# Layer 1 of a decoder: the next pair's projection, rotation and first scores placed inside the present pair's work

## What was changed

The projection to queries and keys of the next pair goes into four of the 8 attention steps, through bank 3. The rotation of its first half goes between the two halves' attention rows, that of its second half among the first two expert steps. Its value projections stand behind the attention loop, its head transposes behind expert steps 3 to 10, one group each, all through bank 3. The first scores of the first half stand behind expert step 13, those of the second half behind the last expert step, ahead of the last output transposes. Combine, norm and row transposes now belong to the pair two ahead. The first pair's own preparation, and the second pair's combine, norm and transposes, stand ahead of the loop; the loop runs over two pairs, and two are written out behind it. The rotation's scratch now shares a buffer with the exponentials, and each step loop begins with a small ScalarE copy ahead of the first exponentials.

```diff
-        xn, xnT = sb2("xn_b", [P, TB, D]), sb2("xnT_b", [P, DT * S])
-        qk, turned = sb2("qk", [P, TB, 512]), sb2("turned", [P, TB, 512])
+        xn, xnT, nextT = sb2("xn_b", [P, TB, D]), sb2("xnT_b", [P, DT * S]), sb2("nextT", [P, DT * S])
+        qk, work = sb2("qk", [P, TB, 512]), sb2("work", [P, TB, 512])
...
         rest, keptT = [x[:, 0:W1 + W0] for x in shared], [x[:, W1 + W0:2 * (W1 + W0)] for x in shared]
-        exps, kept = sb2("exps", [P, W1 + W0]), sb2("kept", [P, W1 + W0])
+        exps, kept = sb2("exps", [P, SPAN[-1][0] + SPAN[-1][1]]), sb2("kept", [P, W1 + W0])
+
...
+        TURN_AT, LATER_AT = (3, 7), (12, 14)
...
+            for h in range(2):
+                gather((1, h))
+            for h in range(2):
+                power(var, rstd, N4["var"]((1, h)), N4["rstd"].sem, (1, h))
+            finish(pool, [idle_gr])
+            with pool.Fori(0, PAIRS - 2) as i:
+                body(i, True)
+            for i in range(PAIRS - 2, PAIRS):
                 body(i, False)
-            body(PAIRS - 1, True)
...
-                    if gr > 0:
+                    if gr == 0:
+
+                        act.activation(idle_s[:, h:h + 1], nmax[h][:, 0:1], ACT.Copy)
...
-                    if n_step < 2:
-                        act.wait_ge(*v_psum(b))
-                        for t in range(TB):
-                            copy(vals[h][:, t, :, 0:RD], bank[h][3][:, t * D:(t + 1) * D].rearrange("p (a c) -> p a c", c=RD), v_r.sem)
                     if n_step >= 2:
                         turned_out(*steps[n_step - 2])
+                        if has_after and 3 <= n_step < 7:
+                            qk_out(after[(n_step - 3) % 2], (n_step - 3) // 2, 3)
                         heads_out(*steps[n_step - 2])
...
+                if has_after:
+                    vals_out(after[0])
+                for b in B:
+                    h = b[1]
+                    if h and has_after:
+                        vals_out(after[1])
...
+                    for k in range(2):
+                        if has_after and TURN_AT[k] <= n < TURN_AT[k] + NG:
+                            qkT_out(after[k], n - TURN_AT[k], 3)
+                        if has_later and n == LATER_AT[k]:
+                            rows_out(later[k], 3)
...
+            def queries_keys(b, t, o):
+
+                h = b[1]
+                if t == 0:
                     pe.wait_ge(*N4["xts"](b))
...
+                    last = pe.matmul(bank[h][o][:, :], nextT[h][:, k * S + t * P:k * S + (t + 1) * P], g["qkv_w"][:, k, 0:512],
+                                     start=(k == 0), stop=(k == DT - 1))
+                last.then_inc(qk_psum.sems[h], 1)
...
+                h = b[1]
+                for t in range(TB):
+                    for k in range(DT):
+                        last = pe.matmul(bank[h][3][:, t * D:(t + 1) * D], nextT[h][:, k * S + t * P:k * S + (t + 1) * P],
+                                         g["qkv_w"][:, k, 512:768], start=(k == 0), stop=(k == DT - 1))
+                last.then_inc(v_psum.sems[h], 1)
...
+            def turn_heads_in(b, gr, k):
+
+                h = b[1]
+                if gr == 0:
                     pe.wait_ge(*rope_r(b))
...
+                for q in range(2):
+                    for t in range(TB):
+                        last = pe.transpose(bank[h][k][:, q * S + t * P:q * S + (t + 1) * P],
+                                            roped[h][:, t, q * RH + gr * GH:q * RH + (gr + 1) * GH, :].rearrange("p a c -> p (a c)"),
+                                            identf[:, :])
+                last.then_inc(qkT_psum.sems[h], 1)
...
                     pe.wait_ge(*kT_r(b, 3 * gr + 3))
                     if gr == 0:
                         pe.wait_ge(*v_r(b))
+
+                        pe.wait_ge(*y_r(b, 0))
+                        if has_after:
+                            pe.wait_ge(*N4["xts"](after[h]))
                     else:
 
                         pe.wait_ge(*av_r(b, gr))
+                        if has_after and gr in (1, 2):
...
                         scores(b, gr + 1)
+                    if has_after and gr in (1, 2):
+
+                        pe.wait_ge(*av_r(b, gr))
+                        queries_keys(after[h], gr - 1, 3)
                     if 1 <= n_step < len(steps) - 1:
                         heads_back(*steps[n_step - 1])
...
                 turn_heads(B[0])
                 weighted(*steps[-1])
+                if has_after:
+                    pe.wait_ge(*av_r(B[0]))
+                    values(after[0])
                 heads_back(*steps[-1])
                 out_projection(B[0])
                 turn_heads(B[1])
                 out_projection(B[1])
+                if has_after:
...
                 turn_normed(N5, B[1], 2)
                 in_projection(B[1])
                 turn_normed(N6, B[0], 0)
-                for e, h in EXPERTS:
+                for n, (e, h) in enumerate(EXPERTS):
                     if (e, h) == EXPERTS[2]:
                         turn_normed(N6, B[1], 0)
...
                     expert(B[h], e)
                     if e == 0:
                         gate_logits(B[h])
+                    for k in range(2):
+                        if has_after and TURN_AT[k] <= n < TURN_AT[k] + NG:
+                            gr = n - TURN_AT[k]
+                            if gr == 0:
+
+                                pe.wait_ge(*gl_r(B[k]))
+                            else:
+                                pe.wait_ge(*qkT_r(after[k], gr))
+                            turn_heads_in(after[k], gr, 3)
+                        if has_later and n == LATER_AT[k]:
+                            pe.wait_ge(*qkT_r(after[k]))
+                            turn_rows(later[k], 3)
+                    if has_after and n == 13:
+
+                        pe.wait_ge(*e_r(B[0]))
+                        scores(after[0], 0)
+                if has_later:
+                    pe.wait_ge(*N4["xts"](later[0]))
                 turn_back(B[0])
-                if not last_turn:
+                if has_after:
                     pe.wait_ge(*e_r(B[1]))
-                    turn_rows(after[1])
+                    scores(after[1], 0)
+                if has_later:
+                    pe.wait_ge(*N4["xts"](later[1]))
                 turn_back(B[1])
 
             for h in range(2):
-                turn_rows((0, h))
-            with pe.Fori(0, PAIRS - 1) as i:
-                body(i, False)
-            body(PAIRS - 1, True)
+                turn_rows((0, h), 0)
+            for h in range(2):
+                for t in range(TB):
+                    queries_keys((0, h), t, 2 + t)
+            for h in range(2):
+                pe.wait_ge(*qk_r((0, h)))
+                for gr in range(NG):
+                    turn_heads_in((0, h), gr, gr)
+                scores((0, h), 0)
+                values((0, h))
+            for h in range(2):
+                pe.wait_ge(*v_r((0, h)))
+                turn_rows((1, h), 3)
+            with pe.Fori(0, PAIRS - 2) as i:
+                body(i, True, True)
+            body(PAIRS - 2, True, False)
+            body(PAIRS - 1, False, False)
...
 
                 attention_rows(B[0])
+                if has_after:
+                    for t in range(TB):
+                        rope(after[0], t)
...
-                    if not last_turn:
-                        if n in (4, 6):
-                            combine(after[n // 2 - 2])
-                        if n in (8, 9):
-                            first_stats(after[n - 8])
-                        if n in (10, 11):
-                            norm_apply(dve, xt(after[n - 10]), xn, mv, rstd, N4, after[n - 10])
+                    if has_after and n < TB:
+                        rope(after[1], n)
+                    if has_later:
+                        if n in (3, 4):
+                            combine(later[n - 3])
+                        if n in (5, 6):
+                            first_stats(later[n - 5])
+                        if n in (7, 8):
+                            norm_apply(dve, xt(later[n - 7]), xn, mv, rstd, N4, later[n - 7])
                 for b in B:
                     output(b)
                 finish(dve, dve_own)
-                if not last_turn:
+                if has_after:
...
-            with dve.Fori(0, PAIRS - 1) as i:
-                body(i, False)
-            body(PAIRS - 1, True)
+            for h in range(2):
+                for t in range(TB):
+                    rope((0, h), t)
+            finish(dve, [rope_a])
+            for h in range(2):
+                combine((1, h))
+            for h in range(2):
+                first_stats((1, h))
+            for h in range(2):
+                norm_apply(dve, xt((1, h)), xn, mv, rstd, N4, (1, h))
+            finish(dve, early_own)
+            with dve.Fori(0, PAIRS - 2) as i:
+                body(i, True, True)
```

(180 more changed lines are left out.)

1 line of the change is left out of this document (removed).

## What the kernel has to compute

```python
# layer 1 attention (16 heads of 16), x after layer 0
q, k, v = heads(ln(x) @ Wq), heads(ln(x) @ Wk), heads(ln(x) @ Wv)
qh, kt = rotate(q) * w, rotate(k)                  # complex rotation by position
scores = (qh . kt) / sqrt(dh) * exp(log_decay)     # causal
attn = softmax(scores)
vals, _ = top_k(attn, 13); attn = attn * (attn >= vals[..., -1:])
x = x + (attn / attn.sum(-1)) @ v @ Wo
# patches: norm, projection, and a scan over the patches
x = x + (rmsnorm(ln(x)) * g_res) @ W_in.T + b_in + depool
# experts: a gate per batch row from the pooled tokens, all 8 experts computed
gates = softmax(top2(mean(ln(x)) @ gate_w.T + gate_b))
x = x + sum_e gates[b, e] * gelu(ln(x) @ expert_w[e].T + expert_b[e])
```

## Baseline

| what | value |
|---|---|
| time, median of 3 runs | 1229.42 us (1227.15 to 1229.51) |
| profiled execution: its time, its span | 1229.06 us, 1227.4 us |
| PE busy | 992.7 us (81%) |
| PEld busy | 754.3 us (61%) |
| DVE busy | 753.3 us (61%) |
| ACT busy | 464.7 us (38%) |
| POOL busy | 170.7 us (14%) |
| granted TensorE clock, mean | 0.893 of full speed |
| chain that ended last, by engine | DVE 20%, PE 16%, issue 4%, ACT 4% |

### Profiler output for the unedited kernel

One profiled execution on the slowest core, in us unless ns is written; L12 is line 12 of the kernel. 1 busy time (PEld: TensorE's weight loads), 2 busy tenths in 40 slices (PEclk: granted clock), 3 DMA queues, 4 the chain that ended last, 5 costly groups with the idle time before them and its releaser, 6 DMA issues. The chain is left out here.

```text
span 1227.4 us, 21027 instructions
## 1 busy us (share of the span) xinstructions
PE 992.7 (81%) x7352; PEld 754.3 (61%) x7352; DVE 753.3 (61%) x2849; ACT 464.7 (38%) x1269; POOL 170.7 (14%) x238
## 2 busy tenths in 40 slices
PE   2989978987995743999999387788779877898778
PEld 1767767666774542777777265575557554676557
DVE  1446675664765542241341699667976699579964
ACT  0224323322332412422420155364545365455535
POOL 3010122113014021110100320102001110100010
PEclk9989978996996865999999698898879898999889
DMA  8010410012000005436430110001000000000000
GB/s 308 13 31 20 149 41 21 18 34 94 0 1 12 1 4 166 147 96 213 140 98 21 35 36 2 1 14 40 2 1 1 32 24 1 1 18 2 2 1 18
DMA packets 42281, 57.11 MB, mean 47 GB/s; under 512 B 7186, under 2 KB 35393, under 8 KB 41936
## 3 DMA queue, kind: packets, MB, share of 16 engines
q1 hardware_dynamic: 28624, 31.78, 8.3%
q0 software_dynamic: 5248, 14.69, 4.0%
q10 hardware_dynamic: 8320, 9.48, 2.4%
HBM read 45.97 MB, written 11.53 MB: 47 GB/s over the span
## 5 line engine op out<-in xcount | busy, mean ns | idle before, releaser
L1782 PE MATMUL bank<-xnT_b,l_expert_w 128*128 128x256 f32 x512 | 114.7, 381 | 3.7 <-ACT xnT_b L1555 3.7
L1782 PEld LDWEIGHTS bank<-xnT_b,l_expert_w 128*128 128x128 f32 x512 | 95.8, 190 | 16.9 <-ACT xnT_b L1555 4.7
L1738 PE MATMUL bank<-identf,kept 128*128 128x128 f32 x384 | 71.5, 348 | 27.5 <-DVE kept L1908 27.5
L1289 PE MATMUL bank<-w,hid 128*128 128x256 f32 (+1 forms) x384 | 85.5, 381 | 0.0
L1592 ACT ACTIVATE exps<-bank,nmax_b 128x256 f32<-128x256 f32 (+7 forms) x256 | 72.9, 396 | 27.2 <-DVE shared L1895 27.2
L1738 PEld LDWEIGHTS bank<-identf,kept 128*128 128x128 f32 x384 | 57.7, 180 | 38.7 <-DVE kept L1908 38.2
L1289 PEld LDWEIGHTS bank<-w,hid 128*128 128x128 f32 (+1 forms) x384 | 65.2, 172 | 19.4 <-issue 4.2
L1908 DVE SCALAR_TENSOR_TENSOR kept<-bank,top,exps 128x256 f32<-128x256 f32 (+7 forms) x256 | 72.6, 350 | 5.1 <-ACT exps L1592 5.1
L1555 ACT ACTIVATE shared<-bank 128x512 f32<-128x512 f32 x96 | 55.1, 597 | 52.2 <-PE bank L1738 52.2
L1228 ACT ACTIVATE hid<-bank,b 128x320 f32<-128x320 f32 x64 | 33.7, 527 | 106.4 <-PE bank L1270 106.4
L1270 PE MATMUL bank<-rowsT,w 128*128 128x320 f32 x256 | 73.0, 445 | 0.0
(11 more groups left out here) (240 smaller groups left out, 2071.6 us busy)
## 6 DMA issues: line engine op xcount, KB each, us to landing
w<-in_L_ffn_w SPq DMA_DIRECT2D x16, 1024.0 KB, 7.5
src<-in_ctxT SPq DMA_DIRECT2D x8, 512.0 KB, 3.4
patch<-in_ctx POOLq DMA_DIRECT2D x8, 512.0 KB, 6.5
slots<-zeros POOLq DMA_DIRECT2D x8, 320.0 KB, 9.5
l_expert_w<-in_L_ffn_expert_wT ACTq DMA_DIRECT2D x1, 2048.0 KB, 10.5
rows<-slots SPq DMA_DIRECT2D x8, 256.0 KB, 6.1
expert_rows<-outr SPq DMA_DIRECT2D x8, 256.0 KB, 2.2
y_dram<-y SPq DMA_DIRECT2D x8, 256.0 KB, 2.6
```

Source lines behind the costliest of these rows:

```text
L1289: last = pe.matmul(bank[h][t][0:n, 0:D], hid[h][:, j, s0:s0 + n], w2[h][:, j, :], start=(j == 0), stop=(j == FT - 1))
L1738: last = pe.transpose(bank[h][q][:, n * P:(n + 1) * P], kept[h][:, o:o + P], identf[:, :])
L1782: last = pe.matmul(bank[h][e % 3][:, o * S:(o + 1) * S], g["expert_w"][:, k, e * D + o * P:e * D + (o + 1) * P], xnT[h][:, k * S:(k + 1) * ...
```

## A guess before measuring

The prediction took layer 1's attention loop as bound by VectorE and its expert stage by TensorE; 1229.4 - 30 (boundaries) + 33 (11 us a pair with a successor) + 5 (first pair) gave about 1237 us, range 1217 to 1251.

## On the chip

Slower: a run takes 1.8% more time than it did.

The changed kernel takes 1251.49 us (median of 4 runs, 1250.27 to 1251.75), beside 1229.47 us of the kernel before in the same runs: a ratio of 1.0185, with a 95% interval of 1.017 to 1.020. It is 22 us slower. Its profiled execution took 1250.27 us, with a span of 1248.6 us and a mean granted clock of 0.881.

The account below looks back on a forecast made before the run.

Parts of the forecast that it names:

- some 2 us of stalls: In each expert stage, transposes waiting for ScalarE's copy through a single bank: some 2 us, within 8 us added there.
- The work among the experts: Second half's transposes and scores, now where TensorE is the limit: two times 1.91 us plus 2.31 us a stage.
- The boundary: Last gelu to the next loop's first maximum: each of three gives back about 10 us, 30 us in all.
- The stretch from the loop to the experts: Serial stretch after attention: two value projections, 3.49 us each, partly covered by waits, cost 3 us a pair.
- The loop itself: Layer 1's attention loop, bound by VectorE (48.00 of 48 us busy): TensorE (36.63) has room for the projection.
- The first pair's preparation: Ahead of the first loop: nothing to hide under, and the next pair's combine and norm delay its first maximum, 5 us.

## Afterwards

### Why the prediction was wrong

The direction was forecast, slower, and the mechanism was named, a wait for a copy through one bank, but the time was set at 1237 us with a range to 1251, and 1251.5 us were measured. One term was mis-sized, and the low clock that follows from it stood in no term.

- **The step that failed** is "some 2 us of stalls" in each expert stage, for transposes that wait for ScalarE's copy through a single bank. The runs showed no wait at every transpose but one long wait of TensorE, ahead of the second group of transposes: 6.53 us in each of three stages. The low clock behind it adds some 2.5 us more. This wait is the main cause of the measured slowdown, and more than all of it: with the second half's rotation moved behind its gate and the head transposes three expert steps later, the idle time fell from 19.6 to 0.1 us, the mean clock of the expert stages rose from 0.92 or 0.93 to 1.00, and the kernel took 1225.6 us, 25.9 us less than the changed kernel and 2.9 us less than the kernel before.
- **Why it was so long.** The prediction counted waits for ScalarE's copies alone, which take 0.6 us each. It did not follow the copy's engine back: on ScalarE the copy stands behind the gelu of step 3, that behind the gate's exponential, and that behind VectorE, which had been given two tiles of rotation, 2.0 us each, just ahead of the second half's expert gate; the gate came 3.5 us later than before. About half of the wait, 3.5 us, was this late gate; the other half was ScalarE's own order. Each move alone left half of the wait: with the rotation moved alone 3.07 us (1240.3 us in all), with the transposes moved alone 3.49 us (1241.0 us).
- **The low clock** was in no term. After the wait 8 expert matmuls took 3.62 us in place of 1.89, which are the levels of 1.2 and 2.4 GHz; expert matmuls and head transposes of all stages were 7.6 us longer than in the run without the wait. The Trainium skill, "TensorE: Matmul & The Clock Gate", section "What's actually happening", says that TensorE's clock gate has these two levels and that it falls back to the low one when TensorE is idle; the trace agrees (6.53 us idle, then 3.62 us in place of 1.89). Not every wait was followed by it: with the transposes moved alone, 8 expert matmuls of the third pair took 1.89 us right behind a wait of 3.49 us.
- **The work among the experts** was forecast at 6.1 us a stage (two times 1.91 us of transposes and 2.31 us of scores). Without the wait the three stages measured 37.2, 37.2 and 36.3 us, against 30.5 to 30.6 before: 6.4 us more on average. Issuing every head transpose twice made the kernel 8.5 us longer (3.3 us in each of the three stages), so this work is paid at its own length, as TensorE has no gap there.
- **The boundary** was forecast to give back about 30 us in all and gave 30.6 us: 19.6, 18.6 and 13.8 us became 11.0, 5.5 and 5.0. The sum came out closer than its parts, which were 8.6, 13.1 and 8.8 us in place of 10 each.
- **The stretch from the loop to the experts** was forecast to lose 9 us by the value projections and lost 4.1 us in all. The forecast took 3.49 us for each from a row whose granted clock was 0.55 of full speed; in their new place they take 1.99 and 1.89 us, and in the second pair the way from the last weighting of the values to the first expert matmul grew by only 1.8 us (16.3 to 18.1). The loop ahead of it was somewhat shorter; why was not tried. The loop itself took the projection as forecast: VectorE was busy for 48.00 of 48 us before and after.
- **The first pair's preparation** was allowed 5 us and took 7.3 us more. The part ahead of layer 1, which the diff doesn't touch, was 4.4 us shorter in the profiled execution, which is luck: in the profiled executions of the four kernels of the experiments, which share this part, it took 674.0 to 678.0 us, against 671.9 us in the changed kernel and 676.3 us before. So the experts, which lost 45.7 us where 24 us were forecast, missed by more than the total shows.

### What to carry to other kernels

When work of one engine is laced into another stage through a single buffer, follow the instruction that empties the buffer back through its own engine's stream, and then through what that stream waits for; the price is the slowest chain behind it, not the copy. Filler work for an engine with idle time belongs behind that engine's small, urgent results (here a gate of 0.2 us instructions), not ahead of them. An idle gap on TensorE may be paid twice, in the gap and in the slower matmuls after it: of the nine gaps of 3.07 to 6.54 us in the expert stages of the changed kernel and the two kernels with one move each, eight were.

### What the runs showed of the hardware

The length of an idle gap alone did not tell what the clock does after it. With the rotation moved alone, TensorE stood still for 3.07 us in each of three pairs. In the second pair the low clock was there at once: 4 transposes took 1.11 us, as after 6.53 us, against 0.60 us at full clock, and the 8 expert matmuls behind them 3.62 us. In the first and third pair the transposes still took 0.66 us, and the clock fell only after work had begun again: the 8 expert matmuls took 2.95 and 2.74 us. The rows of the first pair:

```profile
814.48 0.66 PE L1718 MATMUL bank<-identf,shared 128*128 128x128 f32 x4 [3.07 <-ACT qkT L1566]
814.98 2.95 PE L1836 MATMUL bank<-xnT_b,l_expert_w 128*128 128x256 f32 x8
```

With the transposes moved alone, a wait of 3.49 us brought the low clock in two pairs (3.62 us) and not in the third (1.89 us). What decides between these cases was not measured.

A function change on ScalarE stands in the middle of this chain: the gate's exponential and the gelu each load a table, 1.28 us each time, and ScalarE waited between the two loads for 3.58 us. The Trainium skill, "ScalarE: Activation LUTs", section "What ACT_TABLE_LOAD costs", gives about 1283 ns for the load; the trace agrees. It adds a drain of about 1380 ns to every switch; this trace shows none: the gelu starts at 958.15, 0.01 us after its table load ends, and the load 0.02 us after the exponential.

The place of the hardware loop's jump became visible on VectorE. Between the first and second pair of the changed kernel, across the jump, 7.1 us pass from the end of the last output add (849.5) to the first maximum (856.65); between the second and third, where the code runs straight on, 1.7 us (992.5 to 994.16). In the kernel before, the projection filled this stretch: VectorE's idle time there ended with the copy of its first result. The same semaphores are cleared ahead of both places, so the clearing alone does not explain the 5.4 us between them. But the second pair also begins with four small copies for the gathers of the pair two ahead (0.17 us each), which the third does not have: VectorE idles 4.49 us ahead of the first and 2.08 us between the first and the second. How this divides between the jump and what these copies need was not measured.
